# Position table built on 120 rows and read in 2 KB pieces; biases in two row tiles with the mask apart; memsets beside the convolution; norms by image

## What was changed

The table is expanded ahead of the second layer, on ScalarE and GpSimd, and comes out of eight small matmuls on 120 partitions; it goes to DRAM in two halves by head group and is read back by two DMAs, 64 pieces of 2 KB each. The position part of the biases is a 64-row matmul in one of two row tiles (even and odd groups of heads), the mask part a bf16 matmul of its own. Image 0's convolution is on VectorE, image 1's on PE. Norms are taken by image. The memsets on GpSimd are earlier, image 1's normalisation stands behind image 0's maxima, and part of `exponents` is later.

```diff
+        pos_keys, pos_rows = sb("pos_keys", [C, PAIR]), sb("pos_rows", [C, WS, NH // 2, WS])
+        mask_b = sb("mask_b", [C, 2 * PAIR + NH * WT], BF16)
...
-        postab = nc.dram_tensor("postab", (WS, NH, SIDE * WS), F32, kind="Internal").ap()
+        postab = nc.dram_tensor("postab", (2, WS * SIDE, NH // 2 * WS), F32, kind="Internal").ap()
...
-        def spread_table(eng, y):
-            return eng.dma_start(posraw[y * WS:y * WS + WS, :].rearrange("p (h n) -> p h n", h=NH), postab[:, :, (WS - 1 - y) * WS:(WS - 1 - y) * WS + WT])
+        def expand(eng, lo, hi):
+            base = gate[:, :]
+            return eng(spans[:, lo:hi], bass.AP(base.tensor, base.offset + lo, [list(base.ap[0]), [1, hi - lo], [1, WS], [SIDE, SIDE]]))
+        def spread_table(eng, half):
+            base, n = postab[half], NH // 2 * WS
+            rows_of = bass.AP(base.tensor, base.offset, [[n, WS], [SIDE * n, WS], [1, WS * n]])
+            return eng.dma_start(pos_rows[WT * half:WT * half + WT].rearrange("k y h x -> k (y h x)"), rows_of)
...
-            for b in range(B):
+            for b in reversed(range(B)):
...
-            sp.dma_start(postab.rearrange("k h n -> h k n"), tabs[:, :].rearrange("h (k n) -> h k n", k=WS)).then_inc(tab_out, 16)
+            sp.dma_start(postab.rearrange("s p n -> p s n"), ptab[:, :].rearrange("p (s n) -> p s n", s=2)).then_inc(tab_out, 16)
             sp.wait_ge(tab_out, 16)
-            for y in range(0, WS, 2):
-                spread_table(sp, y).then_inc(pos_in, 16)
-            sp.wait_ge(pos_in, 16 * WS)
+            spread_table(sp, 0).then_inc(pos_in, 16)
+            sp.wait_ge(pos_in, 32)
...
+            pool.memset(mask_b[:, :], 0.0).then_inc(zeroed, 1)
+            for t in (seltz, x2p, x4p):
+                pool.memset(t[:], 0.0).then_inc(zeroed, 1)
...
+            pool.wait_ge(x_in[0], 16)
+            pool.wait_ge(zeroed, 1)
+            pool.tensor_copy(inside(xp, 0), rows(x_raw[:, 0])).then_inc(pad_pool, 1)
+            pool.wait_ge(pad_pool, 2)
             pool.wait_ge(gate_dve, 1)
-            pool.memset(vbd[:], 0.0).then_inc(zeroed, 1)
+            expand(pool.tensor_copy, SPANS_ACT, WS).then_inc(spans_pool, 1)
+            for t in (vbd, hid, a1x, t2p):
+                pool.memset(t[:], 0.0).then_inc(zeroed, 1)
+            pool.wait_ge(mask_in, 16)
+            pool.wait_ge(zeroed, 14)
+            pool.tensor_copy(mask_b[0:C - WT, :], mask_raw).then_inc(mask_pool, 1)
+            pool.wait_ge(mask_pool, 1)
...
-            for t in (x2p, hid, a1x, t2p, x4p, py2):
-                pool.memset(t[:], 0.0).then_inc(zeroed, 1)
...
-            act.copy(inside(xp, 0), rows(x_raw[:, 0])).then_inc(pad_act, 1)
+            act.copy(inside(xp, 1), rows(x_raw[:, 1])).then_inc(pad_act, 1)
+            for half in range(2):
+                lo = WT * half
+                act.activation(pos_keys[lo:lo + WT].rearrange("k (w i) -> k w i", w=2), ident[lo:lo + WT, lo:lo + WT][:, ::-1].unsqueeze(1).to_broadcast([WT, 2, WT]), ACT.Copy,
+                               scale=16.0).then_inc(keys_act, 1)
+            act.wait_ge(gate_dve, 1)
+            expand(act.copy, 0, SPANS_ACT).then_inc(spans_act, 1)
             act.wait_ge(tab_pe, 1)
-            got = PB[0:NH, 3, 0:CPB]
-            shifts = bass.AP(got.tensor, got.offset, [list(got.ap[0]), [1, WS], [SIDE, SIDE], [1, WS]])
-            act.activation(tabs[:, :].rearrange("h (k r x) -> h k r x", k=WS, x=WS)[:, ::-1], shifts, ACT.Sigmoid).then_inc(tab_act, 1)
+            act.activation(ptab[:, :], PB[0:WS * SIDE, 3, 0:NH * WS], ACT.Sigmoid).then_inc(tab_act, 1)
...
+            act.wait_ge(tab_out, 16)
+            spread_table(act, 1).then_inc(pos_in, 16)
+            act.wait_ge(zeroed, 8)
+            act.wait_ge(selt_pe, 1)
+            for g in range(GR):
+                act.activation(seltz[P1 * g:P1 * g + P1, g], PB[P1 * g:P1 * g + P1, 6, 0:C], ACT.Copy, scale=0.5).then_inc(selt_act, 1)
+            def squares(b):
+                act.wait_ge(qk_pe, b + 1)
+                act.activation(qk_sq[:, b], PB[:, 4 + 3 * b], ACT.Square).then_inc(sq_act, 1)
+            def deviations(b):
+                act.wait_ge(nrm_pe, b + 1)
+                act.activation(rnorm[:, b], PB[:, 6, C + C * b:2 * C + C * b], ACT.Sqrt).then_inc(nrm_act, 1)
+            squares(0)
             act.wait_ge(lpu_pe, 1)
-            act.copy(x1[:, 0, 0:PX], PB[:, 0, 0:PX]).then_inc(x1_act, 1)
-            act.copy(x1[:, 0, PX:PX + SHIFT], PB[:, 0, 0:SHIFT]).then_inc(x1_act, 1)
-            act.wait_ge(tab_out, 16)
-            for y in range(1, WS, 2):
-                spread_table(act, y).then_inc(pos_in, 16)
-            for b in range(B):
-                act.wait_ge(qk_dve, b + 1)
-                act.activation(qk_sq[:, b], qk_raw[:, b], ACT.Square).then_inc(sq_act, 1)
-            act.wait_ge(nrm_pe, B)
-            act.activation(rnorm[:].rearrange("p b n -> p (b n)"), PB[:, 7, 0:B * C], ACT.Sqrt).then_inc(nrm_act, 1)
+            act.copy(x1[:, 1, 0:PX], PB[:, 7, 0:PX]).then_inc(x1_act, 1)
+            act.copy(x1[:, 1, PX:PX + SHIFT], PB[:, 7, 0:SHIFT]).then_inc(x1_act, 1)
+            deviations(0)
+            squares(1)
...
-            act.wait_ge(zeroed, 7)
+            act.wait_ge(maskl_pool, 1)
+            half_masks(0)
+            deviations(1)
+            act.activation(junk, junk, ACT.Exp)
+            act.wait_ge(zeroed, 11)
             act.wait_ge(v_pe, B)
             values(0)
             values(1)
-            act.activation(junk, junk, ACT.Exp)
-            act.wait_ge(maskl_pool, 1)
-            half_masks(0)
             half_masks(1)
...
+            dve.wait_ge(pad_pool, 2)
+            acc = rows(x1[:, 0, 0:PX])
...
-            for b in range(B):
-                dve.wait_ge(qk_pe, b + 1)
-                dve.tensor_copy(qk_raw[:, b], PB[:, 4 + b]).then_inc(qk_dve, 1)
-            dve.wait_ge(nrm_act, 1)
-            own.link(dve.reciprocal(rnorm[:], rnorm[:]))
-            dve.tensor_scalar(rnorm[:], rnorm[:], 1.0 / NORM_MIN, None, ALU.min).then_inc(rnorm_dve, 1)
...
+            def raw_products(b):
+                dve.wait_ge(sq_act, b + 1)
+                dve.tensor_copy(qk_raw[:, b], PB[:, 4 + 3 * b]).then_inc(qk_dve, 1)
+            def norms(b):
+                dve.wait_ge(nrm_act, b + 1)
+                own.link(dve.reciprocal(rnorm[:, b], rnorm[:, b]))
+                dve.tensor_scalar(rnorm[:, b], rnorm[:, b], 1.0 / NORM_MIN, None, ALU.min).then_inc(rnorm_dve, 1)
...
+            dve.wait_ge(attn_in, 16)
+            magnitudes()
+            raw_products(0)
+            norms(0)
+            raw_products(1)
             normalise(0)
             dve.wait_ge(maskl_pool, 1)
             dve.wait_ge(qn_dve, 1)
             for h in range(2, HG):
                 dve.tensor_scalar(qbd[:, 0, h], qn[:, 0], maskl[:, h:h + 1], None, ALU.mult).then_inc(qbd_dve, 1)
-            normalise(1)
-            def exponents():
-                own.link(dve.tensor_scalar(mag[:, :].bitcast(I32), raw.bitcast(I32), 0x7FFFFFFF, None, ALU.bitwise_and))
-                own.link(dve.tensor_scalar(mag[:, :], mag[:, :], 1e-8, None, ALU.add))
-                own.link(dve.tensor_scalar(exp2[:, :].bitcast(I32), mag[:, :].bitcast(I32), 0x7F800000, None, ALU.bitwise_and))
-                own.link(dve.scalar_tensor_tensor(up[:, :], exp2[:, :], ROOT2, mag[:, :], ALU.mult, ALU.is_lt))
-                own.mark(dve.scalar_tensor_tensor(up[:, :], up[:, :], 1.0, exp2[:, :], ALU.add, ALU.mult))
+            norms(1)
...
             maximum(0, 1)
-            exponents()
+            normalise(1)
...
             depthwise(1, range(0, NORM2_CUTS[0]))
+            exponents()
             signs()
...
+            def spread_norms(b):
+                pe.wait_ge(rnorm_dve, b + 1)
+                for k in range(2):
+                    for half in range(2):
+                        g = 2 * k + half
+                        if b == 0:
+                            ins = mm(PB[:, spread_at(k) + half, 0:C], seltz[P1 * g:P1 * g + P1, g], rnorm[P1 * g:P1 * g + P1, b], start=True, stop=True,
+                                     tile_position=(P1 * g, 0), skip_group_check=True)
+                        else:
+                            ins = mm(PB[:, 7, C * g:C * g + C], seltz[:, g], rnorm[:, b], start=True, stop=True, skip_group_check=True)
+                ins.then_inc(rnorm_pe, 1)
+            def values():
+                for b in range(B):
+                    pe.wait_ge(xw_pool, 2 * b + 2)
+                    for p in range(2):
+                        ins = mm(PB[:, 5, PX * b + C * p:PX * b + C * p + C], xw[:, b, p], wqkv[:, 2 * C:3 * C], start=True, stop=True)
+                    ins.then_inc(v_pe, 1)
+            def biases(b, some):
                 for p in range(2):
-                    ins = mm(PB[:, 6, PX * b + C * p:PX * b + C * p + C], xw[:, b, p], wqkv[:, 2 * C:3 * C], start=True, stop=True)
```

(158 more changed lines are left out.)

24 lines of the change are left out of this document (11 added, 13 removed).

## The computation

```python
x = x + _dwconv(x, lpu_w)                       # 3x3, by channel
# roll, cut into windows of 64 pixels, then
qkv = (x @ qkv_w.T).reshape(Bw, N, 3, nh, hd).transpose(2, 0, 3, 1, 4)
qn = q / jnp.maximum(jnp.linalg.norm(q, axis=-1, keepdims=True), 1e-12)
kn = k / jnp.maximum(jnp.linalg.norm(k, axis=-1, keepdims=True), 1e-12)
attn = jnp.einsum('bhid,bhjd->bhij', qn, kn) * scale[None]
tbl = jax.nn.hard_swish(table @ cpb_w1.T) @ cpb_w2.T      # 225 positions x 16 heads
bias = 16.0 * jax.nn.sigmoid(tbl[rpi.reshape(-1)].reshape(N, N, nh).transpose(2, 0, 1))
attn = attn + bias[None] + mask                 # the mask by window
attn = jax.nn.softmax(attn, axis=1)             # over the heads
o = jnp.einsum('bhij,bhjd->bhid', attn, v)
```

## The kernel as it stood

| | us |
|---|---|
| median of 3 runs | 175.19 (175.01 to 176.17) |
| the profiled execution's own time | 175.32 |
| its span on the slowest core | 173.3 (cores 170.1 to 173.3) |
| PE busy | 157.9 (91%) |
| VectorE busy | 122.3 (71%) |
| ScalarE busy | 99.3 (57%) |
| GpSimd busy | 19.5 (11%) |

### One profiled run, no edit

One profiled execution on the slowest core, in us unless ns is written; L12 is line 12 of the kernel. 1 busy time (PEld: TensorE's weight loads), 2 busy tenths in 40 slices (PEclk: granted clock), 3 DMA queues, 4 the chain that ended last, 5 costly groups with the idle time before them and its releaser, 6 DMA issues.

```text
span 173.3 us, 3294 instructions; the slowest of 8 cores (170.1 to 173.3 us)
## 1 busy us (share of the span) xinstructions
PE 157.9 (91%) x1306; PEld 101.9 (59%) x1306; DVE 122.3 (71%) x306; ACT 99.3 (57%) x210; POOL 19.5 (11%) x41
## 2 busy tenths in 40 slices
PE   6796989899489999999999998899999988999983
PEld 2474757455469788865555543355554536768942
DVE  0974359998959997965279996599999972300482
ACT  2854357946013324344269995799999956320350
POOL 3639000320500020000000000000000001500000
PEclk9999699999969999999999999999999999999999
DMA  5514388400000000000000000000000000000001
GB/s 142 110 18 57 100 215 247 171 0 6 4 0 0 0 0 0 4 0 0 4 2 0 0 4 0 0 0 4 2 0 4 0 0 2 0 4 0 0 0 61
DMA packets 2851, 5.01 MB, mean 29 GB/s; under 512 B 1426, under 2 KB 2132, under 8 KB 2708
## 3 DMA queue, kind: packets, MB, share of 16 engines
q1 hardware_dynamic: 2064, 4.24, 8.7%
q10 hardware_dynamic: 772, 0.56, 1.5%
HBM read 4.48 MB, written 0.32 MB: 28 GB/s over the span
## 4 chain that ended last, share of the span: by engine, by line
PE 70%; DVE 15%; ACT 5%; DMA 4%; issue 3%; ACTq 1%; DVEq 0%
PE PB L1131 18%; PE PB L1122 14%; PE PB L1098 7%; PE PB L1240 5%; PE PB L994 4%; DVE conv L773 3%; PE PB L943 3%; DMA bias_rows<-postab 2%; DMA early_pack<-in_early 2%; PE PB L1110 2%; DVE prob L743 2%; DVE x2p L763 2%; PE PB L1092 2%; PE PB L1163 2%; PE PB L1282 1%
## 5 line engine op out<-in xcount | busy, mean ns | idle before, releaser
L836 DVE TENSOR_SCALAR prob<-t,adder_pack 128x512 f32<-128x512 f32 (+1 forms) x86 | 33.0, 470 | 0.1
L1131 PE MATMUL PB<-products,adder_pack 128*32 128x512 f32 x104 | 30.6, 604 | 0.4 <-ACT products L551 0.4
L1131 PE MATMUL PB<-prob,adder_pack 128*32 128x512 f32 x152 | 30.6, 597 | 0.0
L551 ACT ACTIVATE products<-PB,n3a 128x512 f32<-128x512 f32 x52 | 30.2, 896 | 0.5 <-DVE t L876 0.5
L1122 PE MATMUL PB<-prob,adder_pack 128*32 128x512 f32 (+1 forms) x110 | 20.7, 561 | 0.0
L1122 PE MATMUL PB<-products,adder_pack 128*32 128x512 f32 (+1 forms) x66 | 19.2, 554 | 0.0
L551 ACT ACTIVATE products<-t2p,n2a 128x512 f32<-128x512 f32 x27 | 16.8, 714 | 2.7 <-DVE t2p L867 2.7
L836 DVE TENSOR_SCALAR prob<-t2p,adder_pack 128x512 f32<-128x512 f32 x45 | 17.9, 490 | 0.1
L1098 PE MATMUL PB<-x2p,ffw 128*128 128x256 f32 x72 | 17.1, 382 | 0.0
L1131 PEld LDWEIGHTS PB<-prob,adder_pack 128*32 128x32 f32 x152 | 13.1, 108 | 5.7 <-DVE prob L836 1.4
L932 PE MATMUL PB<-zeros 128*128 128x512 bf16 x47 | 13.6, 421 | 1.3 <-POOL zeros L357 1.3
(11 more groups left out here) (262 smaller groups left out, 262.9 us busy)
## 6 DMA issues: line engine op xcount, KB each, us to landing
ffw<-in_dw SPq DMA_DIRECT2D x1, 1152.0 KB, 11.8
late_pack<-in_late SPq DMA_DIRECT2D x1, 864.0 KB, 14.4
ffn_pack<-in_ffn SPq DMA_DIRECT2D x1, 594.0 KB, 5.4
adder_pack<-in_adder SPq DMA_DIRECT2D x1, 407.5 KB, 12.6
attn_pack<-in_attn SPq DMA_DIRECT2D x1, 386.0 KB, 7.1
bias_rows<-in_mask ACTq DMA_DIRECT2D x1, 320.0 KB, 6.5
x_raw<-in_x SPq DMA_DIRECT2D x2, 128.0 KB, 3.5
out<-result SPq DMA_DIRECT2D x2, 128.0 KB, 1.7
```

The costliest lines, as they stand in the source:

```text
L551: act.activation(slot[:, 0:PX] if len(src.shape) == 2 else slot, src, ACT.Abs, bias=bias, scale=0.5).then_inc(unit_act, 1)
L836: dve.tensor_scalar(slot[:, 0:PX] if len(src.shape) == 2 and src.shape[-1] == PX else slot, src, w, None, ALU.max).then_inc(unit_dve, 1)
L1131: ins = mm(PB[P1 * j:P1 * j + P1, 3], sel32[:, P1 - 1 - u % P1:2 * P1 - 1 - u % P1], slot, start=False, stop=False, tile_position=(0, P1 * ...
```

## On the chip

The edit cost 3.6% of the run time.

The kernel after takes 181.3 us (median of 4 runs, 181.11 to 181.55) against 175.12 us before: a ratio of 1.0357 (95% interval 1.032 to 1.0394), 6.2 us slower.

The account below looks back on a forecast made before the run. The head was taken as latency-bound, ScalarE's exponential gating the softmax. First exponential 2.0 us late, low clock adding up to 1.5, earlier table taking off 0.6; it took 1.7 us net: 176.9 us, range 174.0 to 179.0.

Parts of the forecast that it names:

- The start of the maxima: VectorE, head: maxima stand behind image 1's norms and start near 24.5 us instead of 25.53.
- The serial walk: Head, program order with old durations: image 0's squares end near 14.8 us, score(0) near 24.2, image 1's norms near 24.5.
- Where the low clock would come: PE gaps around 18 to 23 us: a low clock there would add up to 1.5 us.
- The table lands 2.8 us earlier: Head: table ready near 10.4 us instead of 9.06; store and read land near 14.6, some 2.8 us earlier than before.
- The biases were to shrink by a third on PE: PE, head: the bias work shrinks by about a third; before, PE was busy 4.55 of 4.70 us.
- From the maxima to the exponentials: Head: first exponential needs 6.0 us after the maxima start, normalise(1) standing behind the maxima: 30.5 instead of 28.47.
- The chain passes it on without slack: After the first exponential: the chain before runs through VectorE without slack, so the 2.0 us delay passes on.
- The other side: Strongest way to end not slower: small matmuls and scaled copies pack tighter, clock never drops, maxima near 22, 173.8 us.

## Looking back

### Why the prediction was wrong

It forecast slower, and slower it was, but by 6.2 us (181.3) where it said 1.7 (176.9, range 174 to 179).

**The main cause.** The norms by image, with the order of the work around them, carry the loss: with them alone, table and biases as before, the kernel takes 1.044 times the time of before; with the new table and biases alone 1.011; the whole change 1.036. The two halves overlap, as their sum is more than the whole, and the first half holds the earlier memsets and the swap of the two images' convolutions as well. Its cost was seen in two places: with the norms half alone the maxima of image 0's scores started 4.4 us late on the median core, though its query and key products were on time (11.73 against 11.69 us), and the step from the maxima to the exponentials grew from 2.9 to 5.8 us. The largest single wait that a run has removed is that VectorE copies image 1's raw products ahead of image 0's normalisation. Image 0's norms are ready near 22.4 us, but PE gets its keys at 25.5, after idling 2.1 us; with the copy moved behind image 0's normalisation, the kernel took 178.5 instead of 181.3 us. Before, both images' norms were taken in one pass, and PE had the biases to do meanwhile. Of the other 3.4 us of the loss, image 0's exponentials and the residuals moved forward as well took off 0.4 (178.1 us); no run that keeps the norms by image took off the rest.

**The start of the maxima: the step that failed.** The prediction had the maxima start near 24.5 us, 1 us earlier than before. They started at 29.18. The serial walk itself was sized well: from the end of image 0's squares to the maxima it said 9.7 us, and 10.5 were measured. Its start was 3.9 us out: image 0's squares ended at 18.67 and not at 14.8, as the prediction had the new table matmuls and the convolution's taps ahead of them at high-clock durations. But from 8 to 18 us the granted clock of the slowest core was 0.50 to 0.53, the 1.2 GHz level: eight table matmuls of 16 columns took 3.38 us, and the two taps behind them 2.05, where two took 1.1 at the high level (2.4 GHz). Ahead of that PE had idled twice, 0.8 and 1.1 us; on six of the eight cores (0, 2 and 4 to 7) the clock had not even risen, for their first two taps took 2.04 us. The Trainium skill's page "TensorE: Matmul & The Clock Gate", section "What's actually happening", has the gate follow how busy PE was of late; the trace agrees as far as the slowest core's fall comes right behind these two gaps. With two more matmuls on zeros at the start and two in the gap ahead of the table matmuls, seven cores of eight were at the high clock by the table matmuls or just behind. On one of them the table was ready at 10.44 us and the squares ended at 14.71, where the prediction had them (10.4 and 14.8). The median core ended 2.3 us earlier, but the eighth core stayed low up to 17 us and the time stayed at 181.7; the one run of four in which no core stayed behind took 179.8. So the level of the clock accounts for this step.

**Where the low clock would come.** It was priced at up to 1.5 us, in the gaps at 18 to 23 us. It came from 8 to 18 us instead, and cost more than its price: without it, in the run with zeros, the median core's first query and key products started 3.4 us earlier (13.08 against 16.50). The forecast place was not without ground: with zeros in the earlier gap the second pair of bias matmuls, from 21.4 us on, ran at the low level on seven cores, in part or whole, and took 0.6 to 1.3 us longer. On the core whose squares ended at 14.71 the four mask matmuls of that pair took 1.04 us against 0.61 in the first, and its maxima started at 26.46, so the walk took 11.8 us there.

**The table lands 2.8 us earlier.** Wrong, and it did not matter for the time. The table was ready at 11.57 (10.4 forecast, 9.06 before). From there to the landing the prediction had 4.2 us for the way to DRAM and back; the write took 1.7 us and the two reads alone were in flight 4.2, landing at 17.5 as the eight reads did. PE came for them at 19.8 only. So nothing was gained from the larger pieces. With the clock up in the run with zeros, PE came at 16.3 us on one core and had waited 0.4 us for them. The biases were to shrink by a third on PE; a pair of head groups took 1.74 us at the high clock, where the four matmuls of the old form take 1.9, a tenth less.

**From the maxima to the exponentials.** Forecast 6.0 us, measured 5.77 (2.94 before). Right in size. Its reading was incomplete: with image 0's exponentials and the matmuls that they wait for put ahead of image 1's work, this fell back to 2.9, and the time did not (182.1). ScalarE works without a pause from image 0's value copies to the pointwise weights that PE waits for ahead of image 1's maxima, and the value copies and image 1's masks, done before in waits, now belong to that run. Taking 1.1 us of residuals out of it, on top of that order, then gave 0.9 us at the end of the median core.

**The chain passes it on without slack.** Right for the kernel after: image 0's exponentials 6.5 us late, time 6.2 us up. It is image 1's exponentials that pass it on: with image 0's alone moved up 2.75 us, image 1's did not move and the median core ended 0.7 us earlier.

**The other side** (maxima near 22, 173.8 us): even with the high clock under the table matmuls on most cores the maxima stood at 26.8 on the median core, and with the copy on VectorE moved, at 26.4. The two were not run together, so whether they would reach 22 is not shown.

What stays open: why the clock stays low on one core and not on the next, and what the 3 us are made of that were left after all these moves. The parts seen at the end of the median core (2.3 us with zeros in the gap, 3.2 with the copy moved, 1.7 with exponentials and residuals moved) overlap: the last two together gave 3.6 and not 4.9.

### What to carry to other kernels

Before a stage is split by image, see whether each engine's list lets the first image through: look for a step of image 1 that stands, in an in-order list, ahead of a step of image 0 that is ready sooner. Here that one place was worth 2.8 us. Earlier exponentials gained no time while the same engine's total run up to the next gate was unchanged; count the work between two gates, not the place of one item. And before the landing of a load is priced, ask when its reader comes: here it came 2.3 us after.

### What the runs showed of the hardware

The clock column of the profile was not enough alone. In the kernel after, core 0 shows a granted clock of 1.00 from 8 to 18 us, yet its four tap instructions at 11.24 take the same 2.05 us as on core 3, which shows 0.50:

```profile
8.02 3.38 PE L1051 MATMUL PB<-early_pack,products 128*120 128x16 f32 x16 [0.18 <-ACT products L329]
11.24 2.05 PE L990 MATMUL PB<-xp,diag 128*128 128x256 f32 x4
```

The Trainium skill's page "TensorE: Matmul & The Clock Gate" warns, in "Seeing it yourself", that the recorded clock events can be unreliable. That bears out here: check the clock by the duration of a matmul that is known at both levels.

Two row tiles overlapped, as the durations show. Four 64-row f32 matmuls of 256 columns, two in each row tile, took 1.13 us; six 128-row matmuls of as many columns took 2.86 us before, 0.48 each, so four of them 1.9. With the four bf16 matmuls of the mask, 0.61 us, the biases of two head groups took 1.74 us. The Trainium skill's page "TensorEngine Tiling (Array Packing)", section "When to Use Tiling", recommends row tiling for a contraction of 64. The trace agrees for these four matmuls; with the mask apart, the whole was a tenth shorter only.

One operation on VectorE took four times its neighbours': of three passes over 256 elements in the kernel after two took 0.28 and 0.31 us and the middle one 1.22, just while GpSimd's cast of the mask (11.70, 1.34 us) ran. With the old table path put back, without that cast, the same pass took 0.29 us. The Trainium skill's "GPSIMD Engine Reference", section "Specifications", says that the two share their interfaces to SBUF, with contention for VectorE instructions in a two-port mode or with two inputs from SBUF; the durations agree, but which mode this pass ran in no run here shows.
